# Message passing on one core: bands of sums loaded, added and stored by three engines in place of adding stores, and two of four target streams gathered

### What is the reference?

```python
x, src, dst, edge_attr_128            # (50000, 128), (50000,), (50000,), (50000, 128)
for _ in range(3):
    e = jnp.concatenate([h[src], h[dst]], axis=-1)
    e = jax.nn.relu(e @ Wm1 + bm1)    # 256 -> 256
    e = e @ Wm2 + bm2                 # 256 -> 128
    m = jax.ops.segment_sum(e, dst, num_segments=n_nodes)
    h = jax.nn.relu(jnp.concatenate([h, m], axis=-1) @ Wn + bn)
...
score = K[src] * Q[dst] * (1.0 / np.sqrt(dh)) * Eh
s = jnp.exp(jnp.clip(jnp.sum(score, axis=-1), -5.0, 5.0))
wV = jax.ops.segment_sum(V[src] * s[:, :, None], dst, num_segments=N)
Z = jax.ops.segment_sum(s, dst, num_segments=N)
```

### What was edited?

A group still has 128 edges of each quarter, but a quarter is now cut in two halves, and the groups with b = 0 walk through the first halves, those with b = 1 through the second halves. Windows are then 1, 1, 2, 3 times 128 rows for b = 0 and 1, 2, 2, 3 for b = 1. In the three passes, targets of streams 0 and 1 are picked from windows as before, those of streams 2 and 3 are gathered by GpSimd and turned by TensorE. GpSimd stores nothing in the passes: SyncE loads the rows of the table that a group's sums go to (the bands), VectorE adds them to the sums in PSUM, and ScalarE's queue stores the result without adding. TensorE's sums of a group move behind the first layer of the next. A band's load waits for the store of the previous group of the same half. The attention stage keeps its picks and adding stores, with the new groups and spans, and an adding store there now waits for the previous one of the same half. Setup checks the order of the windows over the halves, in new small VectorE operations after the bases are loaded.

```diff
-SPANS = (1, 2, 2, 3)
-FIRST = (0, 1, 3, 5)
-ALIKE = ((0,), (1, 2), (3,))
-CHUNKS = sum(SPANS)
-WINDOW = P * max(SPANS)
-PICKED = (0, 1, 2, 3)
-FETCHED = tuple(j for j in range(TILES) if j not in PICKED)
-GATHERS = TILES + len(FETCHED)
+SPANS = ((1, 1, 2, 3), (1, 2, 2, 3))
+FIRST = tuple(tuple(sum(spans[:j]) for j in range(TILES)) for spans in SPANS)
+ALIKE = (((0, 1), (2,), (3,)), ((0,), (1, 2), (3,)))
+CHUNKS = max(sum(spans) for spans in SPANS)
+WIDEST = max(max(spans) for spans in SPANS)
+WINDOW = P * WIDEST
+TABLE_AT = (0, 0, 1, 3)
+TABLE_CHUNKS = 6
+LAG = 3
+PARTS = ((0, 1), (3,), (2,))
+PART_AT = (0, 3, 6)
...
+PASS_PLAN = Plan(picked=(0, 1), returned_parts=(0, 1, 2))
+ATTEND_PLAN = Plan(picked=(0, 1, 2, 3), returned_parts=())
...
+def load_base(g, eng, i, b, j):
+
+    return eng.value_load(g.bases[0:1, bass.ds((i + b * g.PAIRS) * TILES + j, 1)], min_val=0, max_val=g.N - WINDOW)
+
+
+def gather_and_add_windows(g, s, pool, runs, gathers, window, n_pairs, plan):
 
 
     def add_group(i, b):
-        bases = [pool.value_load(g.bases[0:1, bass.ds(i * 2 * TILES + b * TILES + j, 1)], min_val=0,
-                                 max_val=g.N - WINDOW) for j in range(TILES)]
+        if not plan.accumulated:
+            return
+        bases = {j: load_base(g, pool, i, b, j) for j in plan.accumulated}
         pool.wait_ge(s["result_ready"][b], i + runs + 1)
 
-        wait_for_scatters(s, pool, 1 - b, i + runs + b)
+        wait_for_scatters(s, pool, b, i + runs, plan.accumulated)
         gate(g, pool)
-        for j in range(TILES):
+        for j in plan.accumulated:
             table, rows_in = window(b, j)
-            pool.dma_start(window_of(table, bases[j], j), rows_in, accum_op=ALU.add
+            pool.dma_start(window_of(table, bases[j], b, j), rows_in, accum_op=ALU.add
                            ).then_inc(s["scattered"][b][j], 16)
...
+def load_bands(g, s, sp, runs, i, b, table, bands, plan):
+
+
+    bases = {j: load_base(g, sp, i, b, j) for j in plan.returned}
+    for j in plan.returned:
+        sp.wait_ge(s["scattered"][b][j], 16 * (i + runs))
+        gate(g, sp)
+        sp.dma_start(bands[b][:, chunks_in_sums(b, j), :].rearrange("p c f -> p (c f)"), window_of(table, bases[j], b, j)
+                     ).then_inc(s["bands_loaded"][b], 16)
+
+
+def return_bands(g, s, act, runs, i, b, bases, window, plan):
+
+
+    for u in plan.returned_parts:
+        act.wait_ge(s["bands_added"][b], (i + runs) * len(plan.returned_parts) + u + 1)
+        gate(g, act)
+        for j in PARTS[u]:
+            table, rows_in = window(b, j)
+            act.dma_start(window_of(table, bases[j], b, j), rows_in).then_inc(s["scattered"][b][j], 16)
+
...
             def windowed(sp):
-                for i in loop(sp, 0, PAIRS):
-                    for b in range(2):
-                        load_offsets(g, s, sp, runs, i, b, g.near_table, near_offsets, "target_rows_found")
-                        load_windows(g, s, sp, runs, i, b, table, windows)
-                        zero(i, b)
+                def step(i, b, with_bands):
+                    if with_bands:
+                        load_bands(g, s, sp, runs, *ahead(i, b, -2), g.sums[k % 2], bands, plan)
+                    load_offsets(g, s, sp, runs, i, b, g.near_table, near_offsets, "target_rows_found")
+                    load_windows(g, s, sp, runs, i, b, table, windows, plan)
+                    zero(i, b)
+
+                step(0, 0, False)
+                step(0, 1, False)
+                for i in loop(sp, 1, PAIRS):
+                    step(i, 0, True)
+                    step(i, 1, True)
+                for b in range(2):
+                    load_bands(g, s, sp, runs, PAIRS - 1, b, g.sums[k % 2], bands, plan)
 
...
             def turn_sources(i, b):
-                pe.wait_ge(s["gathered"][b], (i + runs + 1) * 16 * GATHERS)
-                pe.wait_ge(s["turn_copied"][0], (i + runs) * 2 + b)
+                n = (i + runs) * 2 + b
+                pe.wait_ge(s["gathered"][b], (i + runs + 1) * 16 * plan.gathers)
+                pe.wait_ge(s["turn_copied"][0], n)
                 turn(b, 0, s["ends_turned"][0])
-
-            def pick_targets(i, b, tiles):
-
-                if tiles[0] == 0:
-                    pe.wait_ge(s["turn_copied"][1], (i + runs) * 2 + b)
-                    pe.wait_ge(s["target_rows_found"][b], i + runs + 1)
-                    pe.wait_ge(s["windows_loaded"][b], (i + runs + 1) * 16 * len(PICKED))
-                for j in tiles:
+                if plan.fetched:
+                    pe.wait_ge(s["turn_copied"][1], n)
+                    for j in plan.fetched:
+                        mm = pe.transpose(ps_turn[1][:, j * P:(j + 1) * P], gathered[b][1][:, j, :], g.ident[:, :])
+                    mm.then_inc(s["ends_turned"][1], 1)
...
             def sum_windows(i, b):
                 n = (i + runs) * 2 + b
                 pe.wait_ge(s["messages_ready"], n + 1)
                 pe.wait_ge(s["spread_ready"][b], i + runs + 1)
 
-                pe.wait_ge(s["result_ready"][1 - b], i + runs + b)
-                for j in halves[0] + halves[1]:
-                    u, at = place_of(j)
-                    for c in range(SPANS[j]):
-                        mm = pe.matmul(ps_sum[u][:, (at + c) * D:(at + c + 1) * D], spread[b][:, FIRST[j] + c, :],
-                                       messages[:, j, :], start=True, stop=True)
-                mm.then_inc(s["combined"], 1)
+                pe.wait_ge(s["bands_added"][1 - b], (i + runs + b) * len(plan.returned_parts))
+                if plan.accumulated:
+                    pe.wait_ge(s["result_ready"][1 - b], i + runs + b)
+                for u, streams in enumerate(PARTS):
+                    for j in streams:
+                        at = part_of(b, j)[1]
+                        for c in range(SPANS[b][j]):
+                            mm = pe.matmul(ps_sum[u][:, (at + c) * D:(at + c + 1) * D],
+                                           spread[b][:, FIRST[b][j] + c, :], messages[b][:, j, :],
+                                           start=True, stop=True)
+                    mm.then_inc(s["combined"], 1)
...
+                def step(i, b, first, last):
+                    then, earlier = ahead(i, b, 1), ahead(i, b, -1)
                     first_layer(i, b)
                     if not last:
                         turn_sources(*then)
-                        pick_targets(*then, [0, 1])
+                    if not first:
+                        sum_windows(*earlier)
                     second_layer(i, b)
                     if not last:
-                        pick_targets(*then, [2, 3])
-                    sum_windows(i, b)
+                        pick_targets(*then)
...
             def copy_window_sums(i, b):
 
-                wait_for_scatters(s, act, b, i + runs)
-                act.wait_ge(s["combined"], (i + runs) * 2 + b + 1)
-                for u in range(2):
-                    last = act.copy(window_sums[b][:, 4 * u:4 * u + 4, :].rearrange("p c f -> p (c f)"),
-                                    ps_sum[u][:, :])
-                last.then_inc(s["result_ready"][b], 1)
+                n = (i + runs) * 2 + b
+                bases = {j: load_base(g, act, i, b, j) for j in plan.returned}
+                if plan.accumulated:
+                    wait_for_scatters(s, act, b, i + runs, plan.accumulated)
+                    for j in plan.accumulated:
+                        u, at = part_of(b, j)
+                        act.wait_ge(s["combined"], n * len(PARTS) + u + 1)
+                        last = act.copy(window_sums[b][:, chunks_in_sums(b, j), :].rearrange("p c f -> p (c f)"),
+                                        ps_sum[u][:, at * D:(at + SPANS[b][j]) * D])
+                    last.then_inc(s["result_ready"][b], 1)
+                return_bands(g, s, act, runs, i, b, bases, window_result_of, plan)
...
+            def add_bands(i, b):
+                n = (i + runs) * 2 + b
+                dve.wait_ge(s["bands_loaded"][b], (i + runs + 1) * 16 * len(plan.returned))
+                for u in plan.returned_parts:
+                    dve.wait_ge(s["combined"], n * len(PARTS) + u + 1)
+                    rows = slice(PART_AT[u], PART_AT[u] + part_chunks(b, u))
+                    dve.tensor_tensor(window_sums[b][:, rows, :].rearrange("p c f -> p (c f)"),
+                                      ps_sum[u][:, 0:part_chunks(b, u) * D],
+                                      bands[b][:, rows, :].rearrange("p c f -> p (c f)"),
+                                      ALU.add).then_inc(s["bands_added"][b], 1)
```

More of the change, by code:

```diff
@@ L25 @@
 from contextlib import ExitStack
+from dataclasses import dataclass
 import concourse.bass as bass
@@ L59, with fetched, gathers, pick_chunks @@
 NOT_KEPT, KEPT, KEPT_LATE = range(3)
+@dataclass(frozen=True)
+class Plan:
+    picked: tuple
+    returned_parts: tuple
+    @property
+    def fetched(self):
```

(127 more changed lines are left out.)

239 lines of the change are left out of this document (139 added, 100 removed).

### What did one profiled run look like?

How to read it: one execution, slowest core, us unless ns; L and a number is a source line. 1 busy time by engine, 2 the same in 40 slices (tenths; PEclk the granted TensorE clock), 3 DMA queues, 4 the chain that set the end, 5 groups by cost and what they waited for, 6 DMA issues and landing times. The chain is left out here.

```text
span 5301.3 us, 118273 instructions
## 1 busy us (share of the span) xinstructions
PE 4543.1 (86%) x29424; PEld 3660.2 (69%) x29424; DVE 2923.1 (55%) x8277; ACT 1786.1 (34%) x3641; POOL 3233.3 (61%) x3577
## 2 busy tenths in 40 slices
PE   7799999987999999888999999206999999569953
PEld 6677777767777777686777777105888898444433
DVE  3345544533444545434545544576777676765577
ACT  2222222222222222232222222464444444223367
POOL 1488888842888888616888888115888888000034
PEclk9999999999999999999999999657999999889965
DMA  7788888878778778697878888577999999550257
GB/s 264 226 186 186 186 185 187 186 196 281 153 156 156 155 156 155 130 313 176 156 156 155 156 156 156 158 278 183 195 193 193 192 193 183 165 197 0 90 198 277
DMA packets 722928, 962.64 MB, mean 182 GB/s; under 512 B 98375, under 2 KB 602758, under 8 KB 722854
## 3 DMA queue, kind: packets, MB, share of 16 engines
q0 software_dynamic: 315568, 455.80, 44.6%
q1 hardware_dynamic: 403910, 504.85, 31.9%
q10 hardware_dynamic: 3376, 1.12, 0.1%
HBM read 580.16 MB, written 381.22 MB: 181 GB/s over the span
## 5 line engine op out<-in xcount | busy, mean ns | idle before, releaser
L742 POOL DMA_DIRECT2D sums<-window_sums_m x1176 | 1081.7, 1409 | 148.2 <-issue 82.6
L674 POOL DMA_INDIRECT gathered_m<-sums,numbers_m x784 | 785.1, 1001 | 259.4 <-issue 246.1
L1090 ACT COPY window_sums_m<-ps_sum_m 128x512 f32<-128x512 f32 x588 | 315.7, 589 | 1407.4 <-PE ps_sum_m L1031 1397.8
L1017 PE MATMUL ps_turn_m<-target_row_m,windows_m 128*128 128x128 f32 x4704 | 624.4, 276 | 0.0
L973 PE MATMUL ps_msg_m<-Wm2n_sb,hidden_m 128*128 128x128 f32 x4704 | 579.5, 276 | 2.7 <-issue 2.7
L1017 PEld LDWEIGHTS ps_turn_m<-target_row_m,windows_m 128*128 128x128 f32 x4704 | 575.7, 193 | 0.0
L1031 PE MATMUL ps_sum_m<-messages_m,spread_m 128*128 128x128 f32 x4704 | 573.6, 275 | 2.4 <-DVE messages_m L1145 2.4
L1133 DVE TENSOR_SCALAR hidden_m<-ps_hidden_m,bm_col 128x512 f32<-128x512 f32 x294 | 220.9, 751 | 604.1 <-PE ps_hidden_m L963 604.1
L1145 DVE TENSOR_TENSOR messages_m<-ps_msg_m,bm2n_all 128x512 f32<-128x512 f32 x294 | 203.3, 691 | 635.5 <-PE ps_msg_m L973 635.5
L959 PE MATMUL ps_hidden_m<-turned_m,Wm_sb 128*128 128x512 f32 x1176 | 553.3, 593 | 0.0
L963 PE MATMUL ps_hidden_m<-turned_m,Wm_sb 128*128 128x512 f32 x1176 | 552.6, 592 | 0.0
(11 more groups left out here) (181 smaller groups left out, 7242.6 us busy)
## 6 DMA issues: line engine op xcount, KB each, us to landing
sums<-window_sums_m POOLq DMA_DIRECT2D x588, 128.0 KB
sums<-window_sums_m POOLq DMA_DIRECT2D x294, 192.0 KB
sums_in_u<-sums SPq DMA_DIRECT2D x98, 512.0 KB, 4.0
sums<-new_sums_u POOLq DMA_DIRECT2D x98, 512.0 KB, 4.4
windows_m<-sums SPq DMA_DIRECT2D x392, 128.0 KB
near_offsets_m<-near_table SPq DMA_DIRECT2D x294, 128.0 KB
windows_m<-sums SPq DMA_DIRECT2D x196, 192.0 KB
attn_sums<-zeros SPq DMA_DIRECT2D x99, 272.0 KB, 3.0
```

What stands on the lines that cost most here:

```text
L674: pool.indirect_dma_start(out=into, out_offset=None, in_=table, in_offset=bass.IndirectOffsetOnAxis(ap=index, axis=0)).then_inc(s["gathere ...
L742: pool.dma_start(window_of(table, bases[j], j), rows_in, accum_op=ALU.add).then_inc(s["scattered"][b][j], 16)
L1017: mm = pe.matmul(to, windows[b][:, FIRST[j] + c, :], target_row[b][:, FIRST[j] + c, :], start=(c == 0), stop=(c == SPANS[j] - 1))
L1090: last = act.copy(window_sums[b][:, 4 * u:4 * u + 4, :].rearrange("p c f -> p (c f)"), ps_sum[u][:, :])
```

### What were the times without the change?

| what | value |
|---|---|
| median of three runs | 5310.53 us (5309.2 to 5317.88) |
| profiled execution, its own time | 5303.13 us |
| its span | 5301.3 us |
| busy over the span | PE 86%, PEld 69%, DVE 55%, ACT 34%, POOL 61% |
| pass 1, 130 to 750 us: granted clock, DMA share, GB/s | 0.98, 0.85, 196 |
| pass 2, 1300 to 1900 us: the same | 0.99, 0.77, 154 |
| pass 3, 2500 to 3100 us: the same | 1.00, 0.80, 156 |
| attention, 3700 to 4300 us: the same | 1.00, 0.95, 193 |

### Faster or slower?

New time over old: 0.9726, so faster.

The kernel after takes 5166.53 us (median of four runs, 5164.81 to 5168.8), the kernel before 5310.98 us in the same comparison; the ratio is 0.9726, 95% interval 0.971 to 0.9741. It is faster by 144 us, 2.7%. The profiled execution's span is 5162.6 us beside 5301.3 us, 138.7 us less.

The account below looks back on a forecast made before the run. TensorE and GpSimd were taken to bound the passes, the longer setting about 8.15 us a group: 5310 - 323 + 35 + 23 - 10 = 5035 us, stated as 5045 us, range 4970 to 5190 us; faster 0.88.

Parts of the forecast that it names:

- 58 us were taken back in the sum: In the sum, +35 us for DMA in the first pass and +23 us for pass ends and the later check in setup.
- both had to be relieved: In the three passes TensorE and GpSimd are full at once, about 9.3 us a group, so a gain needs both relieved.
- TensorE's new period: In the passes, 10 matmul records fewer a group at 0.11 us take off 1.1 us, leaving 8.1 us.
- GpSimd's was put at 7.9 us: In the passes, six gathers at 1.31 us and no stores make 7.9 us a group on GpSimd.
- some 6 us a group ... All stay under 8 us: In the passes, SyncE's six window or band loads at about 0.96 us; SyncE, ScalarE and VectorE all under 8 us.
- 323 us for the passes: Gain over the three passes: 294 groups x 1.1 us = 323 us.
- 35 us for pass 1: In the first pass, with its zeros, DMA comes near 1, so 30 to 40 us of the gain is taken back.
- the narrow place: In the passes, DMA is busy 7.2 us of 8.15 a group, share 0.88, near 1 in the first pass.
- A third of the software queue's 5.0 us a group: In the passes, if a third of the software queue's busy time is gathers, six gathers cost 2.5 us a group.
- 20 to 25 us: At the ends of the passes and in setup's later check, another 20 to 25 us lost.
- the forecast 10: In the attention stage, still held by GpSimd's eight issues, a gain of 10 us.
- The way to slower that was named: In the passes, a ring of store, load, addition and store could set 9.7 us a group, 5440 us; slower had 0.09.

### Why was the prediction right in its direction and its gain nearly twice too large?

The time of 5166.5 us lies in the range of 4970 to 5190 us, but near its end; 5045 us was forecast, and of a forecast gain of 265 us 144 came. That it lies inside is partly luck: 58 us were taken back in the sum for DMA in pass 1, for the ends of passes and for setup, none of which these cost, and they happened to offset part of what SyncE cost. Without them the sum would have been 4977 us.

The main cause of the outcome: the change takes 1.1 us a group off TensorE and relieves GpSimd, and then SyncE's own instruction stream becomes the limit: it issues the loads and reads their addresses from SBUF, and from 1400 to 1800 us none of its instructions starts more than 0.21 us after the end of the one before it. The time of a group (128 edges of each of the four streams) in the three passes fell from 9.25 us to 9.16, 8.73 and 8.60 us, not to 8.1 us. A base load is the read of a window's first row number from SBUF into a register, with its register work. When the four for the bands (the table rows that SyncE loads so that a group's sums can be added to them) were taken from SyncE, the transfers keeping their sizes and waits but reading the input instead of the table, the kernel took 4958.6 us, 208 us less, with 8.10 to 8.12 us a group in all passes; that kernel leaves out the accumulation into the table. When one base load was added and nothing else was changed, the kernel took 5330.1 us (one run), 164 us more.

Point by point:

- TensorE and GpSimd were both full before, and both had to be relieved. Right. With the adding stores put back on GpSimd, and the rest of the change kept, the kernel took 5926.6 us (one run): six gathers and four stores fill 11.34 to 11.37 us of GpSimd a group.
- TensorE's new period was put at 8.1 us a group, from ten matmul records fewer at 0.11 us each. Right: with SyncE relieved, TensorE is busy without a gap at 8.10 to 8.12 us a group.
- GpSimd's was put at 7.9 us. It is 6 x 1.25 = 7.5 us from start to start; a gather took 0.95 us and not 1.00 us.
- SyncE was put at "some 6 us a group ... All stay under 8 us". This is the step that failed. It was priced as six loads of 0.96 us, from a row of the timeline in which four issues with base loads between them spanned 3.83 us. Such a span ends with the last issue, so they start (3.83 - 0.33) / 3 = 1.17 us apart, and six make 7.0 us. The issue that loads the near offsets (each edge's row in its window), the issue of pass 1 that writes zeros to the attention sums, the steps of waits and loop and the longer reads come on top. Measured, SyncE took the whole period, 8.6 to 9.2 us, with no wait: 7 issues (8 in pass 1) at 0.59 us, 6 base loads at 0.58 us and more, and reads of bases that often took longer. The trace of the kernel before held nearly the right sum: there SyncE waited 153.6 us in 43 groups, 3.6 us of 9.25, so it worked 5.7 us a group; two more issues and two more base loads, 1.17 us a pair, make 8.0 us, as much as TensorE's new period. The longer reads account for 0.4 of the 0.7 us that pass 2 took beyond that.
- The sum gave 323 us for the passes less 35 us for pass 1, 288 us; they gained 122 us, and 210 us more came when the base loads of the bands went. Together that is 332 us over 3 x 97 intervals, 1.14 us a group, the 1.1 us of the forecast.
- DMA was called the narrow place, with a share of 0.88 and near 1 in pass 1. Wrong: the shares fell to 0.66 and 0.71, and even at 8.1 us a group they were 0.71 and 0.80. Pass 1 was indeed the slowest, yet with SyncE relieved it ran as fast as the others, zeros and all. So DMA didn't hold it; its one issue more on SyncE, about 0.59 us, fits the 0.4 to 0.6 us by which it was slower, though no run left that issue out. Two sizes were off. A third of the software queue's 5.0 us a group was taken for gathers, 2.5 us for six of them; the queue of the kernel after, which holds six gathers and nothing else in the passes, takes 0.192 x 8.7 = 1.7 us. And the hardware queues were put at 4.7 us and took 0.466 x 8.7 = 4.1 us. Together that is 5.7 us a group and not 7.2 us.
- 20 to 25 us were forecast to be lost at the ends of passes and in setup. They weren't: VectorE's first bias addition of pass 1 came at 223.0 us, before the change at 223.5 us, and from the last one of pass 1 to the first of pass 2 it took 210.6 us, before 211.4 us. Attention gained 5 us of the forecast 10.
- The way to slower that was named, a band's load that waits for the store of two groups earlier, with SyncE's other loads in order behind it, didn't bind. With the bands' base loads gone SyncE had time to wait, and waited 126.6 us in 400 for stores, with TensorE full all the same.

VectorE's 137 us in 400 of waiting for the near offsets was the symptom. With the offsets' load put ahead of the bands the wait moved to the bands, and the kernel took 5133.9 us, 33 us less, SyncE being full as before. In passes 2 and 3 that order was worth 77 us, in pass 1 it lost 31 us. It worked through the time that the reads of bases took: they got 0.38 us a group shorter in passes 2 and 3 and 0.33 us longer in pass 1, and the group times changed by -0.41, -0.38 and +0.32 us. Why the reads changed is open.

The Trainium skill, "Perfetto Trace Analysis", section "What 'DMA-bound' means", names among the limits of a DMA-bound kernel the DMA engines and the sequencer that issues, the second seen by a track solid with DMA slices. The trace agrees that they are two limits (0.66 of the engines, SyncE full), but here the track is not solid with slices: seven issues of 0.33 us are 2.3 of 8.7 us, and the rest is the reads of bases, register work and short gaps between instructions.

### What carries over to other kernels?

Give the queue that issues the loads a budget of its own, as for an engine: issues, loads of addresses that are read at run time, waits and loop steps, each from start to start in the trace, per iteration. Or take the period of the kernel before, subtract what that queue waited, and add what the change gives it. The queue has no row in the table of busy times, so look for another sign: a view of its waits that turns empty, while others wait for transfers it issues. Then look at its address loads before thinking of bandwidth. Four fewer a group were worth 208 us here, in a kernel that can't be used as it is; sharing them out among queues was not run.

### What did the runs show of the hardware?

- A DMA issue on SyncE took 0.33 us and came 0.59 us after the one before, and a base load cost 0.56 to 0.58 us more. In the Trainium skill, "DMA: Bandwidth & Descriptors", section "Latency and other measured facts", about 600 ns is stated as the floor of a `tensor_load`. The trace comes to that only for the whole base load with its register operations; the `TENSOR_LOAD` itself took 0.268 us in the median and 0.261 us at least, and the measurement decides.
- That read varies: 0.26 us at best and up to 1.19 us in the kernel after. From 1400 to 1800 us the read that follows four band issues and the offsets' issue took 0.72 us on average, while in pass 2 the second to fourth of the reads ahead of the bands took 0.26 to 0.27 us. With one base load more, put between the bands and the offsets, that one's read took 0.64 us on average in pass 2 and the one behind the offsets 0.33 us. With the bands' bases gone, the longest read in 400 us was 0.302 us. It isn't simply the band issues ahead of it: with the offsets' load first, the read right behind the bands took 0.29 us on average in pass 2. Which transfer or instruction holds it up was not isolated.
- Adding by DMA is dear. With the adding stores put back, the software queue took 0.512 x 11.4 = 5.8 us a group of the 16 engines' time for six gathers and 480 KB added. Less 1.7 us for the gathers, as in the kernel after, that leaves 4.1 us. The same working for the kernel before, 512 KB and four gathers, gives 0.536 x 9.26 - 1.1 = 3.9 us, or 3.6 us for 480 KB. Loading and storing the same 480 KB took 0.466 x 8.7 - 0.092 x 11.4 = 3.0 us (both hardware queues, less windows and offsets as they were with the adding stores), though it is two transfers for one. The gathers' share is carried over from another kernel, so the 3.6 to 4.1 us are an estimate from the queues' shares.
